# Row stores and expert weights moved to ScalarE's DMA queue, with a re-laid static order, in a fused attention and mixture-of-experts kernel

### What is the reference?

```python
# x: (2, 1024, 256) f32; 16 heads of 16; 8 experts, 2 of them for each token
xn = layernorm(x)
q, k, v = xn @ Wq + bq, xn @ Wk + bk, xn @ Wv + bv        # per head
attn = softmax(causal(q @ k.T / 4)) @ v
attn = concat_heads(attn) @ Wo + bo
logits = xn @ Wr
probs = softmax(top2(logits))
moe = sum over the two experts e of a token: probs[e] * ((clip(silu(xn @ Wg[e]), -7, 7) * (xn @ Wu[e])) @ Wd[e])
out = x + attn + moe
```

### Which lines change?

The four stores of normalised rows, the eight loads of gate and up weights (512 KB each) and the eight of down weights (256 KB each) are issued by ScalarE instead of SyncE. The weight loads at the start keep their queue and become a job of the plan. The planner now models each queue as a pipe of 220 bytes per ns. The experts' schedule ends at 375 us of planned time instead of 395, and the gate and up loads are due from 25 us, every 2.5 us, instead of from 40 us, every 3 us. The bias work (`widen`, `bias`) comes behind the fourth quarter's `ln` on VectorE. Each half of a pack has its own semaphore, so that a unit's first chunk waits only for the first half. All orders follow from the changed plan.

```diff
@@ Planner.run
+            if size:
+                queue[engine] = max(queue.get(engine, 0), at + 300) + size / RATE
+                lag = max(queue[engine] - end, 0) + lag
...
-PACE = dict(attention=(40000, 415000), experts=(85000, 395000))
+RATE = 220
+PACE = dict(attention=(40000, 415000), experts=(85000, 375000))
...
-    job("SP", ("ones",), 500, [("POOL", ("const", 1))], due=2000, lag=3000)
+    job("SP", ("ones",), 500, [("POOL", ("const", 1))], due=2000, lag=2000, size=73728)
+    job("ACT", ("weights",), 3200, due=-50, lag=2000, size=1.2e6)
...
-        job("SP", ("x", q), 450, lag=5000 + 1500 * q, due=-10)
+        job("SP", ("x", q), 500, lag=2000, due=-10, size=524288)
...
-        job("SP", ("ln", q), 450, [("DVE", ("ln", q))], due=2000 + q, lag=5000)
+        job("ACT", ("ln", q), 420, [("DVE", ("ln", q))], due=2000 + q, lag=2000, size=524288)
...
-    dve(("widen",), 228, [("DVE", ("v_ones",))], 12000)
+    dve(("widen",), 228, [("DVE", ("v_ones",)), ("DVE", ("ln", 3)), ("ACT", ("weights",))], 12000)
...
-        job("SP", ("wgu", e), 450, [("SP", ("ln", 3))], 40000 + 3000 * e, lag=4000)
+        job("ACT", ("wgu", e), 450, [("ACT", ("ln", 3))], 25000 + 2500 * e, lag=2000, size=524288)
...
-        job("SP", ("wd", e), 450, after, 60000, lag=4000)
+        job("ACT", ("wd", e), 450, after, 60000, lag=2000, size=262144)
...
-        job("SP", ("load", 0, half), 2700, [("SP", ("store", half))], 8 + 10 * half, lag=4500)
+        job("SP", ("load", 0, half), 2700, [("SP", ("store", half))], 8 + 10 * half, lag=2500, size=393216)
...
-        job("SP", ("load", u, 1), 5400, after, 20000 if u == 1 else nat_due(u, 0) - 30000, lag=5000)
+        job("SP", ("load", u, 1), 5400, after, 20000 if u == 1 else nat_due(u, 0) - 30000, lag=2500, size=786432)
...
-        job("SP", ("neg", x), 1350, [("DVE", ("neg", x))], due, lag=1500)
+        job("SP", ("neg", x), 1700, [("DVE", ("neg", x))], due, lag=2000, size=8192)
...
-        job("SP", ("z_load", t), 450, after, m1 + 1000 * t, lag=3000)
+        job("SP", ("z_load", t), 450, after, m1 + 1000 * t, lag=2000, size=262144)
...
-        pack_in = [sem(f"pack_in{i}") for i in range(SLOTS)]
+        pack_in = [[sem(f"pack_in{i}_{c}") for c in range(2)] for i in range(SLOTS)]
...
@@ block.scalar (the same bodies as before in block.sync, now on act)
+            def load_weights(): ...
+            def store_xn(q):
+                act.wait_ge(xn_ready, 4 * (q + 1))
+                act.dma_start(xn_d[P * 4 * q:P * 4 * (q + 1), :].rearrange("(t p) d -> p t d", p=P),
+                             xn[:, span_rows(q), :]).then_inc(xn_out, 16)
+            def load_wgu(e):
+                w = E * DC * 2 * F // 8
+                act.dma_start(wgu[:, w * e:w * (e + 1)], wgu_d[:, w * e:w * (e + 1)]).then_inc(wgu_in, 16)
+            def load_wd(e):
+                w, q = E * DC * D // 8, e % 4
+                wait_filled(act, ("qk", 8 * (q // 2) + 4 + 2 * (q % 2) + 1))
+                wait_filled(act, ("v", 4 * q + 3))
+                act.dma_start(wd[:, w * e:w * (e + 1)], wd_d[:, w * e:w * (e + 1)]).then_inc(wd_in, 16)
...
@@ natural(u, m)
                 if m in (0, EARLY):
-                    pe.wait_ge(pack_in[u % SLOTS], 16 * packs_landed(u, int(u > 0 or m > 0)))
+                    pe.wait_ge(pack_in[u % SLOTS][int(m > 0)], 16 * PACKS * (u // SLOTS + 1))
```

More of the change, by code:

```diff
@@ L124, in stored @@
     return part if qk_tile(k)[2] else PARTS - 1 - part
-def packs_landed(u, half):
-    return PACKS * (2 * (u // SLOTS) + half + 1)
 def neg_of(u, c):
@@ L154, in __init__, with job @@
         self.last = {}
-    def job(self, engine, stage, ns, after=(), due=0, takes=None, frees=None, mode="", lag=None):
+    def job(self, engine, stage, ns, after=(), due=0, takes=None, frees=None, mode="", lag=None, size=0):
         lag = LAG[engine] if lag is None else lag
@@ L159, in job @@
         self.last[engine, stage[0]] = (engine, stage)
-        self.jobs[engine, stage] = (ns, [*after, *([chain] if chain else [])], due, takes, frees, mode, lag)
+        self.jobs[engine, stage] = (ns, [*after, *([chain] if chain else [])], due, takes, frees, mode, lag, size)
     def run(self):
@@ L180, in run @@
         bank_of = {}
+        queue = {}
         self.start = {}
@@ L187, in run @@
                 for key, at in open_.get(engine, {}).items():
-                    ns, _, due, takes, frees, own, _ = self.jobs[key]
+                    ns, _, due, takes, frees, own, _, _ = self.jobs[key]
                     if takes:
@@ L205, in run @@
             engine, stage = key
-            ns, _, _, takes, frees, own, lag = self.jobs[key]
+            ns, _, _, takes, frees, own, lag, size = self.jobs[key]
             if takes:
@@ L228, in run @@
                     open_.setdefault(later[0], {})[later] = ready[later]
-        self.end = max(self.start[key] + self.jobs[key][0] + self.jobs[key][6] for key in self.jobs)
+        self.end = max(self.start[key] + self.jobs[key][0] for key in self.jobs)
         return order, bank_of
@@ L275, in make_plan @@
         due = 10 * n + 6 + op if k < 4 else 15000 + 1500 * (k - 4)
-        after = [("ACT", ("xnt", 2 * b + n, c)) for c in range(DC)]
+        after = [("ACT", ("xnt", 2 * b + n, c)) for c in range(DC)] + [("ACT", ("weights",))]
         pe(("qk1", k), 853, after, due=due, takes=("qk", k))
@@ L284, in make_plan @@
         if op:
-            job("SP", ("store", w), 1350, [("POOL", ("lo", k))], due=due, lag=2500)
+            job("SP", ("store", w), 1500, [("POOL", ("lo", k))], due=due, lag=2000, size=786432)
     for t in range(NT):
@@ L356, in make_plan @@
             if g == 0:
-                after += [("SP", ("ln", 3)), ("PE", ("xnt", 3, 1))]
+                after += [("ACT", ("ln", 3)), ("PE", ("xnt", 3, 1))]
             job("ACT", ("exp", g, h), width * 0.833 + 50, after, due, frees=("s", g, h))
@@ L388, in make_plan @@
         due = m0 + (m1 - m0) * i / MAX_TILES
-        after = [("DVE", ("list",)), ("SP", ("ln", 3))] if i == 0 else []
+        after = [("DVE", ("list",)), ("ACT", ("ln", 3))] if i == 0 else []
         if i >= 2:
@@ L395, in make_plan @@
             frees=("x", i))
-        pe(("gu1", i), 853, [("ACT", ("xgt", i)), ("DVE", ("experts",)), ("SP", ("wgu", 7))], due + 500, ("gu", i))
+        pe(("gu1", i), 853, [("ACT", ("xgt", i)), ("DVE", ("experts",)), ("ACT", ("wgu", 7))], due + 500, ("gu", i))
         pe(("gu2", i), 853, [("PE", ("gu1", i))], due + 500)
@@ L402, in make_plan @@
             frees=("h", i))
-        pe(("d", i), 853, [("ACT", ("hidt", i)), ("SP", ("wd", 7))], due + 2000, ("d", i))
+        pe(("d", i), 853, [("ACT", ("hidt", i)), ("ACT", ("wd", 7))], due + 2000, ("d", i))
         job("ACT", ("yo", i), 280, [("PE", ("d", i))] + ([("POOL", ("scatter", i - 2))] if i >= 2 else []), due + 2000,
@@ L411, in make_plan @@
             after += [("DVE", ("sum", t - ZS))]
-        job("SP", ("z_load", t), 450, after, m1 + 1000 * t, lag=3000)
+        job("SP", ("z_load", t), 450, after, m1 + 1000 * t, lag=2000, size=262144)
         after = [("SP", ("z_load", t)), ("DVE", ("proj", t)) if t < LATE else ("POOL", ("residual", t))]
         dve(("sum", t), 912, after, m1 + 1000 * t)
-        job("SP", ("out", t), 450, [("DVE", ("sum" if t < LATE else "proj", t))], m1 + 1000 * t + 500, lag=2500)
+        job("SP", ("out", t), 450, [("DVE", ("sum" if t < LATE else "proj", t))], m1 + 1000 * t + 500, lag=2000, size=131072)
     order, bank_of = p.run()
@@ L640, in spread_ones @@
                              ones_row[MAXROW:KROWS, :].unsqueeze(1).to_broadcast([PARTS, SLOTS * UH, T])).then_inc(ones_in, 16)
[L642 to L645, removed]
             def store(w):
@@ L664, in load_half @@
                         sp.dma_start(pack[row:row + HD * length, u % SLOTS, c, :, :],
-                                     src.rearrange("r d h t -> (r d) h t")).then_inc(pack_in[u % SLOTS], 16)
+                                     src.rearrange("r d h t -> (r d) h t")).then_inc(pack_in[u % SLOTS][c], 16)
             def load(u, half):
@@ L683, in neg_rows @@
                                  negt[begin + UH * HALF * c0:begin + UH * HALF * c1, :]).then_inc(neg_in[u % SLOTS], 16)
[L685 to L694, removed]
             def load_z(t):
@@ L712, in store_out @@
                 sp.dma_start(out_d[P * t:P * (t + 1), :], x[:, t, :]).then_inc(out_done, 16)
-            walk("SP", {"x": load_x, "ones": spread_ones, "ln": store_xn, "store": store, "load": load, "neg": neg_rows,
-                        "wgu": load_wgu, "wd": load_wd, "z_load": load_z, "out": store_out})
+            walk("SP", {"x": load_x, "ones": spread_ones, "store": store, "load": load, "neg": neg_rows, "z_load": load_z, "out": store_out})
             sp.wait_ge(out_done, 16 * NT)
@@ L804, in _, with load_weights @@
         def _(act):
+            def load_weights():
+                act.dma_start(wqk[:, :, :, :], wqk_d).then_inc(wqk_in, 16)
```

(8 more changed lines are left out.)

### Where does the old version spend its time?

The page is one execution under the profiler, slowest core; times in us unless marked ns, Lnnn a source line. Parts: engine busy times, 40 slices in busy tenths (PEclk is TensorE's granted clock), DMA queues, the critical chain, the costliest instruction groups (busy, mean ns, idle before and its releaser), DMA issues.

```text
span 520.9 us, 7959 instructions
## 1 busy us (share of the span) xinstructions
PE 445.1 (85%) x2401; PEld 214.1 (41%) x2401; DVE 319.1 (61%) x1006; ACT 256.9 (49%) x646; POOL 159.6 (31%) x200
## 2 busy tenths in 40 slices
PE   1599528978997999999899988999899999999835
PEld 0376213433244345544445444445344444444414
DVE  0946517998786677676446664676646666731283
ACT  0174215431654765665354644564555565667621
POOL 3376005450013134223322332224322442343110
PEclk9999858698898999999899998999999999999976
DMA  7249967680026007213601080014400110010292
GB/s 257 82 158 311 210 192 189 121 277 22 0 49 116 1 24 129 55 33 73 123 8 32 31 145 11 21 41 97 98 21 29 32 43 12 30 44 2 85 306 94
DMA packets 37376, 46.95 MB, mean 90 GB/s; under 512 B 5840, under 2 KB 30545, under 8 KB 37335
## 3 DMA queue, kind: packets, MB, share of 16 engines
q1 hardware_dynamic: 32727, 35.93, 27.5%
q0 software_dynamic: 3744, 9.31, 6.2%
q10 hardware_dynamic: 864, 1.19, 0.8%
HBM read 31.47 MB, written 15.60 MB: 90 GB/s over the span
## 4 chain that ended last, share of the span: by engine, by line
PE 64%; DMA 12%; DVE 7%; SPq 6%; issue 5%; ACT 3%; POOL 2%; ACTq 0%; POOLq 0%
PE psum L1251 13%; PE psum L1289 11%; PE psum L1232 11%; PE psum L1213 10%; PE psum L1318 6%; PE psum L1144 4%; SPq L664 3%; DMA packq<-negt 3%; ACT probs L845 3%; DVE psum L958 3%; PE psum L1277 3%; DMA xg<-xn_rows,token 2%; DMA packk<-qk_parts 2%; PE psum L1309 2%; DMA stage<-expert_rows 2%
## 5 line engine op out<-in xcount | busy, mean ns | idle before, releaser
L845 ACT ACTIVATE probs<-psum 128x512 f32<-128x512 f32 (+3 forms) x384 | 160.9, 506 | 69.0 <-PE psum L1232 58.3
L958 DVE CUSTOM_DVE_ANT_0 psum<-psum,maskrow 128x128 f32<-128x128 f32 (+3 forms) x256 | 122.0, 506 | 56.2 <-PE psum L1213 55.1
L1232 PE MATMUL psum<-packq,packk 99*128 99x512 bf16 (+3 forms) x384 | 95.7, 340 | 21.4 <-issue 11.9
L961 DVE TENSOR_REDUCE mxa<-psum 128x1 f32<-128x512 f32 x128 | 87.8, 686 | 26.1 <-PE psum L1213 26.0
L1213 PE MATMUL psum<-packk,packq 96*128 96x512 bf16 (+3 forms) x384 | 97.6, 338 | 7.3 <-DMA packk<-qk_parts 4.3
L1289 PE MATMUL psum<-wgu,xgt 128*128 x156 | 84.3, 624 | 5.4 <-issue 4.6
L1251 PE MATMUL psum<-probs,v 128*32 128x512 f32 (+3 forms) x768 | 81.3, 504 | 5.7 <-POOL probs L796 4.4
L796 POOL TENSOR_SCALAR_AFFINE_SELECT probs<-probs 128x512 f32<-128x512 f32 x64 | 43.9, 688 | 106.7 <-ACT probs L845 106.3
L788 POOL DMA_INDIRECT expert_rows<-tile_bufs,slots x39 | 39.4, 1011 | 102.3 <-ACT tile_bufs L885 98.0
L1232 PEld LDWEIGHTS psum<-packq,packk 99*128 99x128 bf16 x384 | 34.1, 99 | 83.6 <-issue 44.3
L1213 PEld LDWEIGHTS psum<-packk,packq 96*128 96x128 bf16 x384 | 36.7, 100 | 61.5 <-issue 25.2
(11 more groups left out here) (115 smaller groups left out, 410.8 us busy)
## 6 DMA issues: line engine op xcount, KB each, us to landing
qk_parts<-stage SPq DMA_DIRECT2D x24, 256.0 KB, 3.2
wgu<-in_wgu SPq DMA_DIRECT2D x8, 512.0 KB, 7.8
stage<-expert_rows SPq DMA_DIRECT2D x16, 256.0 KB, 4.4
packq<-qk_parts SPq DMA_DIRECT2D x16, 192.0 KB, 5.0
packk<-qk_parts SPq DMA_DIRECT2D x16, 192.0 KB, 5.3
x<-in_x SPq DMA_DIRECT2D x4, 512.0 KB, 8.4
xn_rows<-probs SPq DMA_DIRECT2D x4, 512.0 KB, 3.0
packq<-qk_parts SPq DMA_DIRECT2D x16, 128.0 KB, 5.5
```

The source lines that it names most:

```text
L845: act.activation(probs[:, g % RING, h, 0:width], psum[:, bank, 0:width], ACT.Exp, scale=SCALE)\
L958: ins = dve.tensor_tensor_reduce(out=chunk, in0=chunk, in1=maskrow[:, BANK - width:], scale=1.0, scalar=NEG, op0=ALU.add, op1=ALU.max, acc ...
L961: ins = dve.tensor_reduce(into, chunk, op=ALU.max, axis=AX.X)
L1232: pe.matmul(psum[:, bank, 0:width], packk[0:KROWS, u % SLOTS, j // HALF, h, P * (j % HALF):P * (j % HALF + 1)], packq[0:KROWS, u % SLOTS, ...
```

### How fast was the old version?

| what | value |
|---|---|
| median of 3 runs | 523.32 us (522.78 to 525.25) |
| profiled execution | 522.6 us, span 520.9 us |
| TensorE busy | 445.1 us (85% of the span) |
| VectorE busy | 319.1 us (61%) |
| ScalarE busy | 256.9 us (49%) |
| GpSimd busy | 159.6 us (31%) |
| SyncE's DMA queue | 35.93 MB, 27.5% of 16 engines |
| ScalarE's DMA queue | 1.19 MB, 0.8% |

### Did it help?

Faster: a run takes 3.0% less time than it did.

The kernel after takes 508.84 us (median of 4 runs, 507.23 to 509.73) against 524.29 us for the kernel before on the same chip. The ratio is 0.9701, 95% interval 0.9658 to 0.9745: 15.5 us less by the medians. The profiled execution took 507.23 us, the shortest of the four, with a span of 505.4 us, 15.5 us shorter than the span before.

A forecast was written before the change was run, and what follows sets the result against it. TensorE was taken to bound the kernel's middle, with gains only where it idles: 3.5 (start) + 8 (first unit) + 2 (clock) + 8 (end), about 21 us, less 4 for new waits: 17 us, so 506 us, range 497 to 517.

The forecast's parts named there:

- the end: Kernel's tail: with experts ending 20 us earlier in the plan, sums of scattered rows fall under attention; 8 us less.
- The start: Kernel's start: statistics begin when x lands, about 9.5 us instead of 13.50, with bias work behind them; 3.5 us in the sum.
- The first unit: First unit's packs and scores: weights on another queue, issued sooner, leave the packs' path; about 8 us less.
- 2 for the clock: Around TensorE's hole in the first unit, where the clock shows half to eight tenths: 2 us less.
- strongest counter-case: Weights from about 30 us share engines with first stores and packs, ScalarE's issues delay its work: 529 us; slower 0.06.
- The deduction for new waits: Whole kernel: 4 us taken off the summed gain of about 21 us for new waits in the re-laid order.

### Why the forecast of 506 us came close, and which of its steps failed

The forecast was 17 us less, and the measured gain is 15.5 us. That the total came so close is in part luck: its terms were off in both directions, and the errors cancelled.

**The main cause is the end, and its term was too small.** The forecast counted 8 us there for experts that end 20 us earlier in the plan (planned time 375 us instead of 395). In the traces the stretch from the end of attention to the end of the kernel went from 20.9 us to 8.7 us, 12.2 us of the 15.5. Before, the last expert product ran at 485.4 us, and only behind its scatter could the 4 MB of expert rows be read. VectorE's order put all sixteen sums ahead of the last normalisation, so TensorE stood 10.87 us. After, that product ran at 465.5 us, most reads and sums lay under attention, and the wait was 0.81 us. With the experts' end changed alone in the kernel before, the time fell by 8.8 us (ratio 0.9833, 0.9769 to 0.9898) and this stretch was 10.3 us. With it put back alone in the kernel after, the time rose by some 4 us (0.9781 against 0.9701, intervals touching) and the stretch was 15.2 us.

**The place of the last normalisation has a share too.** In that last variant the experts end as late as before, yet the stretch is 5.7 us shorter than before (15.2 against 20.9 us). There the normalisation stands behind six of the sixteen sums, so TensorE's transposes and projections run beside the other ten, and the kernel ends on the sums. Moved ahead of all the sums in the kernel before, it gained nothing (ratio 1.0018, 0.9973 to 1.0062): the wait went from TensorE to VectorE, which stood 12.58 us while sums that were ready waited in line. So the late rows need to come early, or the waiting job has to stand between the sums; the second is read from the trace and was not tried by itself. The forecast did not have it.

**Part of the end is the clock's.** The last 8 head transposes and 16 projections took 1.97 and 4.94 us before, where the granted clock was 0.50 (1.2 GHz) from 505 to 515 us, behind the idle time of TensorE, and 1.09 and 3.69 us after, at 1.00 (2.4 GHz): 2.1 us of the 12.2. The shorter wait alone does not bring this. With the gate and up loads held in the kernel after, attention ended at the same time and the wait was 0.81 us too, but the granted clock was 0.50 from 498 to 500 us, the transposes took 1.97 us, and the stretch was 10.2 us instead of 8.7. Why the clock was higher in the one trace stays open.

**The start: the mechanism held, the term was mis-sized.** The forecast took 3 to 4 us for statistics that no longer wait for the bias product. It set the landing of x at about 9.5 us, from the median of four loads. The first quarter landed earlier: the statistics began at 5.97 us instead of 13.50, and the first transposes at 11.87 instead of 18.87. With the bias work put first again and all else kept, the kernel after took 514.58 us (ratio 0.9797, 0.9747 to 0.9847): the start is worth 5 us at the end, of its 7 us at the source.

**The first unit: this step failed.** The forecast counted 8 us, and 2 for the clock, for weights that leave SyncE's queue, and so no longer stand ahead of the first unit's packs. Nothing of this is seen. The weights went out at 26.5 us instead of 42.2 and met the first packs. The last piece of a pack took 12.54 us to land, as before (12.47), TensorE stood 12.75 us for it, and the first scores began 5.5 us later than before in spite of a start 7 us earlier. What had been an 11.9 us hole before the real scores became a hole before the first ones. The forecast had named this itself as its strongest counter-case, weights issued early that share the engines with the first packs, but gave it no part in the sum. The page "DMA: Bandwidth & Descriptors" of the Trainium skill says in its section "Issuing engines are not separate DMA queues" that transfers issued by SyncE, ScalarE and GpSimd run on the same 16 DMA engines, so that spreading them saves issue time alone. By that rule a queue of its own gives the packs no bandwidth, and the traces agree: the DMA engines' share is 1.03 to 1.14 in the three windows of 10 us from 30 to 60 us after. With the row stores and weights back on SyncE's queue the packs landed 3.7 us sooner, and the time was 510.95 us: a ratio of 0.9747 against 0.9701, with overlapping intervals.

**Moving the weights out of the way gained nothing either.** With the gate and up loads held until the packs had landed, the hole fell from 12.75 to 2.87 us and the first scores came 8.6 us earlier, yet the time was 508.62 against 508.84 us. Part of this is the edit's own cost: ScalarE stood 11.82 us for the packs and the issues, TensorE stood 3.70 us for ScalarE, and ScalarE was back at work only 3.0 us earlier. The 4 MB then delayed a later store, for which ScalarE waited 5.01 us. From 70 to 90 us VectorE is 9.7 to 9.9 us of every 10 busy with the routing and GpSimd 10, and the chain of waits runs through GpSimd. TensorE, though given 0.56 and 0.50 of its clock instead of 0.81 and 0.68, lost nothing there that can be seen in the time. The forecast read the idle time of TensorE in the front as a price. That there is slack behind it is likely from these rows, but not shown: no run closed the hole without stopping another engine.

**The deduction for new waits was needed.** The forecast took off 4 us. Attention ends only 3.3 us earlier although the start alone brings 6.0 us there. Ending the experts earlier costs some of it: attention ended 1.3 us later for it in the kernel after and 4.7 us later in the kernel before. Some 1.4 us are left. The rest of the re-laid order was not tried by itself. One place that the trace suggests: the additions of the bias to x, done by GpSimd from 31 to 45 us before, now run from 67 to 90 us between masks and q, k parts, since the bias work stands behind the start. Before, the chain of waits did not touch them; after, 13 us of it lie in them. How much time they cost was not tried and stays open.

### What carries over to other kernels?

Look at what the tail has to do after its last producer, not only at the engine that idles in it: here 4 MB of reads and sixteen sums could start only behind the last expert tile, and ending that stream earlier gained 4 to 9 us where moving the waiting job ahead of all the sums gained nothing. On an engine that takes its list in order, such a move makes the jobs behind it wait; look for a place where both sides have work. Before counting a hole on the busiest engine at its length, look at the next 40 us of the other engines, and at which of them the chain of waits runs through. An edit that closes a hole by holding an engine moves the hole to that engine: read its idle time as well. Moving a transfer to another queue moves its issue, and if it is then issued earlier it can delay what is waited for now: the first scores began at 48.90 us with the weights issued early on ScalarE's queue, and at 40.32 us with them held.

### What did the runs show of the hardware?

A median time to land hides the first of a series. Of four loads of 512 KB issued within 2.4 us, with a median of 8.4 us to landing, the first had landed by 5.97 us of the span, 5.2 us after its issue began.

Issue on one queue was slow while large loads of another were under way. In the kernel after, SyncE's pack loads of 31 to 38 us took 1.36 to 2.23 us each to issue in four cases, behind the 4 MB of weights on the other queue; the median over the 48 of each form is 0.43 us. With the weights held back, none took over 1.00 us. That the DMA engines are busy is not enough for it: their share was 1.03 from 30 to 40 us and 1.11 from 40 to 50 us, and the pack loads issued from 44.5 to 52.9 us took 0.45 us or less.

The granted clock can differ between two runs with the same work and the same wait. From 498 to 500 us it was 1.00 in the kernel after and 0.50 in the one with the weights held, and 8 transposes took 1.09 and 1.97 us.
